# Expert weights loaded ahead of the tokens, computed waits for the result loads, and TensorE sums for the last chunk

### Which function is being tuned?

```python
# x (32, 128, 128), cond_512 (32, 64); 16 heads of width 8; 8 experts, top 2, hidden width 512
def _L0_cond_ref(x, s, ...):                       # attention with q = k = v
    kx = modulated_linear(x, s, k_aff_w, k_aff_b, k_w, k_b).reshape(B, N, H, D)
    scores = jnp.einsum('bnhd,bnjd->bnhj', kx, kx) / math.sqrt(D)   # heads against heads, per token
    out = jnp.einsum('bnhj,bnjd->bnhd', softmax(scores), kx).reshape(B, N, F)
    return modulated_linear(out, s, o_aff_w, o_aff_b, o_w, o_b)

def _L0_ffn_ref(hidden_states, Wr, br, W1, b1, W2, b2, ln_w, ln_b):
    x = hidden_states.reshape(-1, h)
    topk_vals, topk_idx = jax.lax.top_k(x @ Wr.T + br, 2)
    topk_w = softmax(topk_vals)
    out = 0
    for e in range(8):
        cw = sum(topk_w * (topk_idx == e), axis=-1)
        out = out + cw[:, None] * (gelu(x @ W1[e].T + b1[e]) @ W2[e].T + b2[e])
    z = out + x
    return (z - mean(z)) * rsqrt(var(z) + 1e-12) * ln_w + ln_b

x = x + _L0_ffn_ref(_L0_cond_ref(x, cond_512, ...), ...)
```

### What was edited?

SP's and PE's register reads of `slot_tab` lose their run-time bounds check. The first weights of the 15 `late` slots are issued before the token rows of the last 22 slots, not between them. DVE works out from the counts, for each chunk, how many result tiles have to have landed (`count_needed`), and SP waits for these numbers (read into registers) in place of fixed ones. The mean and variance come from the two halves of each `bn_stats` for 16 batches in one go, not from one `bn_aggr` for each batch. For the last chunk, PE adds both experts' results and the residual by three products with the identity into PSUM, where DVE and ACT read them.

```diff
@@ -167,10 +177,13 @@
             m = n if n < LATE else n - len(late)
             return w1b[:, m % NB], m - NB
 
+        left = SF[:, :, :, :, :].rearrange("p j a h s -> p (j a h s)")
+        holds = left[:, 0:C * LISTS * E].rearrange("p (c r e) -> p c r e", c=C, r=LISTS)
+        shift = left[:, 1024:1024 + LISTS * E].rearrange("p (r e) -> p r e", e=E)
+        slot_of = left[:, 1280:1280 + C * E].rearrange("p (c e) -> p c e", e=E)
         spare = kT[:, :, :].rearrange("p j n -> p (j n)")
         stats = spare[:, 0:6 * B].rearrange("p (b k) -> p b k", k=6)
-        mv = spare[:, 6 * B:8 * B].rearrange("p (b k) -> p b k", k=2)
-        var, y0, y1, nb = (spare[:, n * B:(n + 1) * B].unsqueeze(2) for n in range(8, 12))
+        twice, var, y0, y1, nb = (spare[:, n * B:(n + 1) * B].unsqueeze(2) for n in range(7, 12))
         yg = av[:, :, :, :].rearrange("p j h f -> p (j h f)").rearrange("p (c j t f) -> p c j t f", c=C, j=J, t=TOP)
         res = yg[:, :, :, 1]
 
...
@@ -185,13 +198,19 @@
+        summed = {C - 1: pX}
+
+        def whole(c):
+
+            return tiles(summed[c]) if c in summed else yg[:, c, :, 0]
...
@@ -227,16 +246,21 @@
                 sp.wait_ge(s["b2_kept"], 16)
                 load(b2p[0:P, :, :], b2d.rearrange("e a f -> a e f"), s["b2_placed"])
 
-                def load_slot(n):
+                def load_tokens(n):
 
                     p, r = home(n)
                     sp.wait_ge(s["slots_ready"], r + 1)
                     sp.wait_ge(scattered[chunk_of(r)], 16 * TOP * J)
                     if n >= NX:
                         sp.wait_ge(y_out[(n - NX) % NY], 16 * ((n - NX) // NY + 1))
-                    tile = sp.value_load(slot_tab[p:p + 1, r, 1:2], min_val=0, max_val=TILES - 1)
+                    tile = sp.value_load(slot_tab[p:p + 1, r, 1:2])
                     load(xg[:, n % NX], xs[bass.ds(tile * 128, 128), :], xg_in[n % NX])
-                    expert = sp.value_load(slot_tab[p:p + 1, r, 0:1], min_val=0, max_val=E - 1)
+
+                def load_weights(n):
+
+                    p, r = home(n)
+                    sp.wait_ge(s["slots_ready"], r + 1)
+                    expert = sp.value_load(slot_tab[p:p + 1, r, 0:1])
                     weights, used = up_weights(n)
                     if used is None:
                         sp.wait_ge(s["s_ready"], C)
...
@@ -247,11 +271,9 @@
 
                 def results_in(c):
 
-                    if c == 0:
-                        sp.wait_ge(s["o_ps"], J * (C + 1))
-                    last = K if c == C - 1 else TOP * J * (C - 1) + E - 1
                     for u in range(NY):
-                        sp.wait_ge(y_out[u], 16 * len(range(u, last, NY)))
+                        if c in until:
+                            sp.wait_ge(y_out[u], until[c][u])
                     rows = yd[c * 128 * J * TOP:(c + 1) * 128 * J * TOP, :]
                     load(yg[:, c], rows.rearrange("(p j t) f -> p j t f", j=J, t=TOP), y_in[c])
 
...
@@ -259,8 +281,22 @@
                     sp.wait_ge(s["fin_ready"], c + 1)
                     load(out[:, c * J:c * J + J], res[:, c], s["out_done"])
 
-                for n in range(K):
-                    load_slot(n)
+                for n in range(LATE):
+                    load_tokens(n)
+                    load_weights(n)
+                for n in range(LATE, LATE + len(late)):
+                    load_weights(n)
+                for n in range(LATE, K):
+                    load_tokens(n)
+                    if n >= LATE + len(late):
+                        load_weights(n)
+                sp.wait_ge(s["o_ps"], J * (C + 1))
+                sp.wait_ge(s["needs_ready"], 1)
+                until, done = {}, 0
+                for c in (C // 2 - 1, C - 3, C - 2, C - 1):
+                    until[done] = [sp.value_load(landed[0:1, c, u:u + 1], min_val=16,
+                                                 max_val=16 * len(range(u, K, NY))) for u in range(NY)]
+                    done = c + 1
                 for c in range(C):
                     results_in(c)
                 for c in range(C):
...
@@ -491,7 +528,7 @@
                     act.wait_ge(s["dev_ready"], 1 + c // (C // 2))
                     for j in range(J):
                         b = c * J + j
-                        last = A.activation(res[:, c, j], yg[:, c, j, 0], ACT.Identity, scale=y1[:, b], bias=nb[:, b])
+                        last = A.activation(res[:, c, j], whole(c)[:, j], ACT.Identity, scale=y1[:, b], bias=nb[:, b])
                     last.then_inc(s["scaled"], 1)
 
                 for c in range(C):
...
@@ -657,6 +694,33 @@
                     V.tensor_tensor(out=slot_tab[:, n], in0=found[:, :], in1=slotno[:, n], op=ALU.add
                                     ).then_inc(s["slots_ready"], 1)
 
+                def count_needed():
+
+                    link(V.tensor_scalar(out=last_row[:, :, :], in0=base[:, :, :], scalar1=127.0, scalar2=None,
+                                         op0=ALU.add))
+                    link(V.tensor_scalar(out=last_tile[:, :, :], in0=last_row[:, :, :], scalar1=7, scalar2=None,
+                                         op0=ALU.logical_shift_right))
+                    link(V.tensor_tensor(out=shift[:, :, :], in0=first[:, 1:LISTS + 1], in1=full[:, 0:LISTS],
+                                         op=ALU.subtract))
+                    every = [128, C, LISTS, E]
+                    link(V.tensor_tensor(out=holds[:, :, :, :],
+                                         in0=full[:, 1:LISTS + 1].unsqueeze(1).broadcast_to(every),
+                                         in1=last_tile[:, :, :].unsqueeze(2).broadcast_to(every), op=ALU.is_ge))
+                    link(V.scalar_tensor_tensor(out=holds[:, :, :, :], in0=holds[:, :, :, :], scalar=-FAR,
+                                                in1=shift[:, :, :].unsqueeze(1).broadcast_to(every),
+                                                op0=ALU.mult, op1=ALU.add))
+                    link(V.tensor_reduce(out=slot_of[:, :, :], in_=holds[:, :, :, :].rearrange("p c r e -> p c e r"),
+                                         axis=AX.X, op=ALU.min))
+                    link(V.tensor_tensor(out=slot_of[:, :, :], in0=slot_of[:, :, :], in1=last_tile[:, :, :],
+                                         op=ALU.add))
+                    link(V.tensor_reduce(out=needed[:, :], in_=slot_of[:, :, :], axis=AX.X, op=ALU.max))
+                    link(V.tensor_tensor(out=through[:, :, :], in0=needed[:, :].unsqueeze(2).broadcast_to([128, C, NY]),
+                                         in1=turn_of[:, :].unsqueeze(1).broadcast_to([128, C, NY]), op=ALU.add))
+                    link(V.tensor_scalar(out=rounds[:, :, :], in0=through[:, :, :], scalar1=2, scalar2=None,
+                                         op0=ALU.logical_shift_right))
+                    V.tensor_scalar(out=landed[:, :, :], in0=rounds[:, :, :], scalar1=16.0, scalar2=None, op0=ALU.mult
+                                    ).then_inc(s["needs_ready"], 1)
+
                 def shift_residual(c):
                     if c == 0:
                         dve.wait_ge(s["res_in"], 16)
...
@@ -667,29 +731,34 @@
                 def total(c):
 
                     b = c * J
-                    dve.wait_ge(y_in[c], 16)
-                    dve.wait_ge(s["z_ready"], c + 1)
-                    link(V.tensor_tensor(out=yg[:, c, :, 0], in0=yg[:, c, :, 0], in1=yg[:, c, :, 1], op=ALU.add))
-                    link(V.tensor_tensor(out=yg[:, c, :, 0], in0=yg[:, c, :, 0], in1=zrow[:, b:b + J, 0, 0:F],
-                                         op=ALU.add))
+                    if c in summed:
+                        dve.wait_ge(s["sum_ps"], 1 + list(summed).index(c))
+                    else:
+                        dve.wait_ge(y_in[c], 16)
+                        dve.wait_ge(s["z_ready"], c + 1)
+                        link(V.tensor_tensor(out=yg[:, c, :, 0], in0=yg[:, c, :, 0], in1=yg[:, c, :, 1], op=ALU.add))
+                        link(V.tensor_tensor(out=yg[:, c, :, 0], in0=yg[:, c, :, 0], in1=zrow[:, b:b + J, 0, 0:F],
+                                             op=ALU.add))
                     for j in range(J):
-                        last = V.bn_stats(out=stats[:, b + j], in_=yg[:, c, j, 0])
-                    link(last)
-                    for j in range(J):
-                        last = V.bn_aggr(out=mv[:, b + j], in_=stats[:, b + j])
+                        last = V.bn_stats(out=stats[:, b + j], in_=whole(c)[:, j])
                     return last
 
                 def inverse_deviations(c0, c1):
 
-                    v, a, r, n, m = (t[:, c0 * J:c1 * J] for t in (var, y0, y1, nb, mv))
-                    link(V.tensor_scalar(out=v, in0=m[:, :, 1:2], scalar1=LN_EPS, scalar2=None, op0=ALU.add))
+                    v, a, r, n, m, k = (t[:, c0 * J:c1 * J] for t in (var, y0, y1, nb, twice, stats))
```

(35 more changed lines are left out.)

### What does the profiler show before the change?

How to read it: one execution, slowest core, us unless ns; L and a number is a source line. 1 busy time by engine, 2 the same in 40 slices (tenths; PEclk the granted TensorE clock), 3 DMA queues, 4 the chain that set the end, 5 groups by cost and what they waited for, 6 DMA issues and landing times.

```text
span 380.0 us, 7562 instructions
## 1 busy us (share of the span) xinstructions
PE 263.6 (69%) x2022; PEld 235.0 (62%) x2022; DVE 272.3 (72%) x499; ACT 221.4 (58%) x649; POOL 171.3 (45%) x168
## 2 busy tenths in 40 slices
PE   4125724755759988988997997799787999891000
PEld 2005604645648986976995997698677888791000
DVE  3679999999999989988998995942900000019996
ACT  3342351454468599588689756748563676670632
POOL 6000008308408736855874872786773444443000
PEclk9999955866958999999999998999998999996555
DMA  6999994101156176136527515623755666686016
GB/s 239 405 420 415 412 423 191 43 35 37 54 149 170 44 181 167 48 88 165 128 64 169 155 50 121 170 74 93 186 147 141 172 167 167 158 265 257 31 34 187
DMA packets 35219, 62.90 MB, mean 166 GB/s; under 512 B 5389, under 2 KB 18911, under 8 KB 34923
## 3 DMA queue, kind: packets, MB, share of 16 engines
q1 hardware_dynamic: 29851, 52.11, 45.4%
q0 software_dynamic: 4320, 8.47, 6.3%
q10 hardware_dynamic: 1008, 1.84, 1.4%
HBM read 34.33 MB, written 28.52 MB: 165 GB/s over the span
## 4 chain that ended last, share of the span: by engine, by line
DVE 34%; PE 24%; issue 12%; SPq 10%; ACT 10%; DMA 5%; POOL 3%; ACTq 0%; POOLq 0%
DVE av L574 8%; PE pH L825 6%; DVE prod L538 5%; PE pY L839 5%; SPq L209 5%; DVE SF L540 4%; PE pO L771 4%; PE pZ L771 4%; SPq L237 3%; SPq L239 3%; DMA xg<-xs 2%; ACT h L423 2%; DVE kT L676 2%; POOL xs L317 2%; DVE av L673 1%
## 5 line engine op out<-in xcount | busy, mean ns | idle before, releaser
L317 POOL DMA_INDIRECT xs<-zrow,row_x x64 | 78.9, 1233 | 96.6 <-DVE zrow L605 78.0
L323 POOL DMA_INDIRECT yd<-yb,xg x71 | 86.6, 1220 | 77.1 <-ACT yb L431 53.8
L839 PE MATMUL pY<-w2T,h 128*128 x568 | 76.9, 279 | 6.6 <-ACT yb L431 4.4
L423 ACT ACTIVATE h<-pH,w1b 128x128 f32<-128x128 f32 x224 | 64.6, 380 | 23.6 <-PE pH L825 23.6
L839 PEld LDWEIGHTS pY<-w2T,h 128*128 128x128 f32 x568 | 70.6, 195 | 9.1 <-issue 9.1
L574 DVE TENSOR_TENSOR av<-pair 128x2048 f32<-128x2048 f32 x32 | 71.2, 2287 | 0.3
L825 PE MATMUL pH<-xgT,w1b 128*128 128x128 f32 x448 | 65.7, 293 | 7.2 <-issue 3.7
L825 PEld LDWEIGHTS pH<-xgT,w1b 128*128 128x128 f32 x448 | 58.5, 204 | 13.5 <-issue 10.9
L672 DVE TENSOR_TENSOR av<-av 128x512 f32<-128x512 f32 x8 | 5.3, 668 | 64.8 <-DMA av<-yd 64.6
L771 PE MATMUL pO<-ident,av 128*128 128x128 f32 x256 | 35.8, 301 | 8.5 <-DVE av L574 8.5
L538 DVE TENSOR_TENSOR prod<-pX,pair 128x4608 f32<-128x4608 f32 x8 | 39.6, 4952 | 2.8 <-ACT pair L376 2.8
(11 more groups left out here) (135 smaller groups left out, 364.9 us busy)
## 6 DMA issues: line engine op xcount, KB each, us to landing
xs<-fill SPq DMA_DIRECT2D x21, 780.0 KB, 13.2
w1b<-in_w1s_dram SPq DMA_DIRECT2D x56, 258.0 KB, 2.9
xg<-xs SPq DMA_DIRECT2D x71, 65.0 KB, 2.4
av<-yd SPq DMA_DIRECT2D x8, 512.0 KB, 6.9
prod<-in_w1s_dram SPq DMA_DIRECT2D x8, 258.0 KB, 2.8
w2T<-in_w2t_dram SPq DMA_DIRECT2D x1, 2048.0 KB, 24.9
xall<-in_x_dram SPq DMA_DIRECT2D x1, 2048.0 KB, 28.9
out_dram<-av SPq DMA_DIRECT2D x8, 256.0 KB, 2.2
```

The source lines that it names most:

```text
L317: GP.indirect_dma_start(xs, index, zrow[:, c * J + j, t, :], None).then_inc(scattered[c], 16)
L323: GP.indirect_dma_start(yd, index, yb[:, n % NY, :], None, bounds_check=C * 128 * J * TOP - 1, oob_is_err=False).then_inc(y_out[n % NY], 16)
L423: last = A.activation(h[:, n % 2, q], pH[n % 2][:, 128 * q:128 * q + 128], ACT.Gelu, bias=weights[:, FF + q:FF + q + 1])
L839: PE.matmul(py, h[:, u, q], w[:, bass.ds(expert * (Q * F) + q * F, F)], start=q == 0, stop=False)
```

### How fast was the old version?

| what | before |
|---|---|
| device time, median of 3 runs | 382.18 us |
| profiled execution: its own time | 381.71 us |
| profiled execution: its span | 380.0 us |
| PE busy (share of the span) | 263.6 us (69%) |
| DVE busy | 272.3 us (72%) |
| ACT busy | 221.4 us (58%) |
| POOL busy | 171.3 us (45%) |
| last slot's last matmul ends | 343.6 us |
| first and last `av<-yd` load of results issued | 336.1 and 349.4 us |
| first DVE addition of results, end of the last DVE instruction | 340.2 and 377.3 us |
| PE's granted clock, 320 to 345 us and 352 to 380 us | 1.00 and 0.50 |

### What did the forecast say?

The prediction took PE's pace to bound the last slots, then DVE's serial tail: results at 351.5 us, products 5, statistics 0.9, joining 3.0, finishing 10.7, store 2.7, span near 374, device time 375.5 us, range 369.5 to 381.

### Did it help?

The edit saved 4.5% of the run time.

| | before | after |
|---|---|---|
| device time, median | 380.88 us (three runs beside the change) | 363.65 us |
| ratio, 95% interval | 1 | 0.9554 (0.9488 to 0.9619) |
| span of the profiled execution | 380.0 us | 361.8 us |
| last slot's last matmul ends | 343.6 us | 338.9 us |
| SP's first load of results | 336.1 us | 321.5 us |

A fourth run of the kernel before took 431.68 us, in a slow state, and isn't counted; with it the median beside the change is 381.53 us.

What follows compares the result with a forecast made beforehand.

Steps and rivals of the forecast that it cites:

- what removing the checks gives, and from when: Last 22 slots: SP free at 278.3 us, fifteen weight loads at about 1.0 us; 6 us regained, taken by the late start.
- near 292: SP's queue: the fifteen weight loads ahead of the last chunk's tokens were to end at this time in us.
- near 330: SP's queue: loads of results for chunks 0 to 3 at this time in us, slots being through near 320.
- PE ends near 343 us as before: End of the last 22 slots on PE: at PE's pace, 2.07 us a slot, the late start takes the 6 us gained.
- The last chunk's results land near 351.5: Ahead of DVE's tail: the last chunk's results arrive at 351.5 us, while DVE adds up chunks 0 to 6 until 353.
- PE's three products cost about 5 us there: Last chunk's sums on PE: about 5 us at a fallen clock, where DVE's two additions took 1.4.
- The final stage: DVE's serial tail after the last chunk's sums: statistics 0.9 us, joining 3.0, finishing 10.7, last store 2.7.
- The rival for slower, 384 us: Fifteen loads keep 1.18 us, PE idle till 298 restarts at low clock, slots end near 351; chance of slower 0.06.

### Why was the prediction wrong?

The prediction was 375.5 us with a range from 369.5 to 381; the kernel took 363.65. The direction was right; the gain forecast, 6.2 us, was little more than a third of what came.

**The main cause.** The gain came mainly from the run-time bounds check behind each register read of `slot_tab`. (A slot is one tile of 128 token rows of one expert; for each the sync engine issues two loads, the rows and the expert's first weights, with a register read ahead of each.) With the checks removed alone, everything else as before, the kernel took 366.38 us against 380.88 beside it: 14.5 us of the 17.2. With SP's checks alone put back into the change it took 377.67 us, with PE's alone 367.41. The chain runs like this: the sync engine needs 1.17 us from one slot load to the next with the check and 0.91 without; its queue holds the result loads behind the slot loads, so these begin at 321.5 us in place of 336.1; VectorE, which is idle for 48 us or more until then and doesn't wait afterwards, begins its last 34 to 37 us at 325.2 in place of 340.2.

**The step that failed: what removing the checks gives, and from when.** The prediction let the 15 late weight loads begin at 278.3 us, when the sync engine is free in the kernel before, priced a load at "about 1.0 us", an estimate that rested on no row, and let the gain only offset the late start of the last slots. It left everything ahead of those 15 loads unchanged. But the 16 loads of chunk 6, the last but one, lose their check too: they follow each other in 0.96 us and not in 1.18, which gives 3.2 us. And they begin 4.6 us sooner, at 256.12 and not at 260.69 us, because TensorE's queue has a check in each slot too, to which the prediction gave nothing: with that check alone put back they began at 259.96 us, and the span was 4.3 us longer. So the sync engine issued the last of them at 270.5 us, 7.8 us before the forecast's 278.3. The price of a load was nearly right: the 15 weight loads took 0.94 us each, from 271.43 to 285.52 us. (Fifteen loads of 1.0 us from 278.3 end at 293.3; the prediction's "near 292" is 0.91 us a load.) The late tokens' loads thus started at 285.5 us and the loads of results at 321.5, not "near 330".

**"PE ends near 343 us as before."** It ended at 338.9. The pace was about right, 2.0 us a slot against 2.07 predicted; the loads that it waits for started 6.5 us before the forecast. The cost of loading the weights first was also foreseen: TensorE idled for 12.2 us. With the old order it ended at 331.0, yet the kernel was slower, 372.42 us.

**"The last chunk's results land near 351.5."** This is the largest miss, 12 us, and the forecast's sum ran through it: they landed at about 339.1. The prediction let the last load wait for all 71 slots. The computed waits ask for 67, since four slots are empty, and the load went out at 335.7, before the last slot was done on TensorE. With the fixed waits back it went at 340.4, and the kernel took 370.75 us. The last chunk was thus not what the end hangs on; VectorE's row of additions was. By the forecast VectorE came to the last chunk's statistics at 356.5 us (351.5 and 5 for the sums), and it did so at 344.4, which is all of the miss in the span (374 forecast, 361.8 measured). Of these 12.1 us the last chunk's landing and sums explain 3.5, as VectorE was to be busy with the other chunks until 353 anyway; the other 8.6 come from the loads of results, which went 8.5 us earlier than forecast: 6.5 of it stood already at the late tokens' first load, by the step above, and the rest came from 29 loads at 0.93 us and from the register reads.

**"PE's three products cost about 5 us there."** They took 2.8 us, since TensorE had idled for 0.35 us only and its granted clock was 1.00. With fixed waits it idled for 7.6 us, at a granted clock of 0.57 (mean of 339 to 350 us, full speed being 2.4 GHz), and the three took 4.7. The price was about right for a condition that didn't arise, though its own working gives more: one product has the columns that took 2.05 us slow, and three would be 6.2. The move of these sums to TensorE held nothing up: with the statistics and the sums both put back the kernel took 367.13 us, 3.5 us more.

**The final stage: right.** VectorE bound it, finishing took 10.7 us, and it overlapped TensorE's slots once its inputs came early. The register reads between the slot loads and the result loads took 9.5 us, much as allowed for.

**The rival for slower, 384 us**, had the loads keep 1.18 us. The kernel with the sync engine's checks back tried just that: TensorE did idle, 16.8 us, but it ended at 344.6 and the time was 377.67. That the check gone from TensorE's queue (4.3 us) and the shorter final stage (3.2 us) offset the rest is worked out from the other kernels, not tried.

**What adds up to less than its parts.** Each part of the change, undone alone, costs between 3.5 and 14.0 us, which sum to 37, twice the gain. Beside the checks the rest brought little: 366.38 us with the checks removed alone, 363.65 with the whole change, which is 2.7 us by the medians and 2.1 by the spans; the intervals of the two ratios overlap (0.9576 to 0.9690 and 0.9488 to 0.9619). Order and computed waits depend on one another. Loading the weights first makes TensorE's slots end at 338.9, which with fixed waits holds the last chunk up; the computed waits repair that and put 9.5 us of register reads into the sync engine's queue, which the new order pays for. With the checks removed alone the last slot is done at 330.3, the fixed waits cost nothing, and VectorE begins at 324.1, 1.1 us before it does in the change. So the 2.1 us of the spans are no more than the final stage's 3.2 less this 1.1. That a kernel with the checks removed and only the final stage changed would take about 363.9 - 3.2 = 360.7 us of span is an estimate from these traces; it wasn't run.

**What the change left in.** The 16 new register reads ahead of the result loads still have their bounds check: in the trace of the changed kernel they are mostly 0.54 to 0.58 us apart, 0.27 of it for the read and two pieces of 0.15 and 0.02 us for the check. By an estimate from these rows about 0.24 us of each, 4 us in all, could go from the queue on which VectorE's start hangs. The end would gain less: the last chunk's sums are ready at 342.0 us and VectorE comes to them at 344.4, so from 2.4 us on it would wait for them. This wasn't run.

### What carries over to other kernels?

Look for the queue that has no busy row. A queue that only issues can set the end of a kernel whose engines all have idle time: follow the chain of work through it, divide its time by its issues, and read the pieces between two issues one by one, as each is paid for every issue. Then apply a saving to every issue in that queue, and to every queue that has the same instruction, not only to the stretch where the change is looked for. And where a load or a weight moves ahead of others in such a queue, ask what stands behind it: the same change that shortened this queue kept TensorE waiting for 12 us, which was free only because VectorE's work hung on the queue's end and not on TensorE's.

### What was not expected of the hardware?

- A bounds check on a register value costs the sync engine 0.26 us of queue time, a quarter of a load whose DMA issue itself takes 0.33 us and whose register read takes 0.27. That comes to 44 x 0.26 = 11 us over the last 22 slots, two loads each. The Trainium skill, "Trainium Kernel Development and Optimization", section "Key Constraints", says that spreading DMAs over several engines' queues saves only the sequencer's issue time; in this kernel that issue time was what the end hung on, while the DMA engines were busy for 0.64 of the stretch from 286 to 336 us of the kernel before. No run here spreads these loads over several queues.
- The same check on TensorE's queue, once a slot, delayed the whole kernel by 4.3 us: with it alone put back chunk 6's loads began 3.8 us later and the span ended 4.3 us later.
- TensorE's clock after idling: the first 8 products (4 matrices of 128x128) of the late slots took 2.05 us after 3.4 us of idling in the kernel before and again 2.05 us after 12.2 us in the change, against 1.06 in the slots behind, at a granted clock of 1.00. The longer wait cost no more in restarting. "TensorE: Matmul & The Clock Gate" of the Trainium skill, section "What's actually happening", names 1.2 and 2.4 GHz as the two levels; the ratio of 1.9 between these rows agrees with that.
